# Product-key attention on one core: counted waits on VectorE in place of drains, and attention matmuls padded to 128 rows

### What does this kernel compute?

```python
h = concat([patches(x), txt], axis=1)                 # (64, 132, 64)
h = h + rwkv_attention(layernorm(h))                  # not touched
y = layernorm(h)
q = (y @ Wq).reshape(b, n, 8, 64) * 64 ** -0.5        # 8 heads
sim = einsum('bnhd,pkhd->pbnhk', y @ Wq_pk, pk_keys)  # two halves, 64 keys each
scores, idx = top_k(sim, 16)                          # of each half
score = scores[0][..., :, None] + scores[1][..., None, :]
final, at = top_k(score.reshape(..., 256), 16)        # 16 cells of a 64 x 64 table
w = softmax(final)
k = sum(w * keys_table[cells]); v = sum(w * values_table[cells])
attn = softmax(where(causal, q @ k.T, -max))          # 132 x 132 for each batch and head
h = h + (attn @ v) @ Wo
```

### What was edited?

1. VectorE: a semaphore `step` counts VectorE's own finished steps of `select`. Each drain becomes a wait until the step that wrote the input is counted; some steps are split into parts with waits of their own. A second semaphore, `summed`, does this for the weighted sums of the gathered rows. Both are reset at the end of each pass. In `attend` the last minimum of the row maxima moves from the slot 6 to the slot 7.
2. Attention and side scores: `yt`, `mh`, `wqs`, `kT`, `qT` and `ya` get 128 partitions, of which the lower 64 hold zeros, and the query takes 128 columns of weights. So these matmuls have 128 rows in place of 64.
3. The causal mask of a group of batches is written into PSUM first, by one bf16 matmul of 198 columns for each batch (zeros for the early half), and q·k is added to it.
4. V is loaded as 128 partitions x 66 (two DMAs of 264-byte rows) and turned by three transposes in place of six.

```diff
-        mh = sb("mh", [C, 2 * HEADS * NK])
-        later = sb("later", [HALF, HALF], bf16)
+        mh = sb("mh", [128, 2 * HEADS * NK])
+        later = sb("later", [HALF, 3, HALF], bf16)
...
-        yt = [sb(f"yt{p}", [C, BLK]) for p in range(2)]
-        wqs = sb("wqs", [C, HEADS, C])
+        yt = [sb(f"yt{p}", [128, BLK]) for p in range(2)]
+        wqs = sb("wqs", [128, (HEADS + 1) * C])
...
-        kT = sb("kT", [C, ATT])
-        vT = sb("vT", [C, ATT])
-        ya = sb("ya", [C, ATT])
-        qT = sb("qT", [C, ATT])
+        kT = sb("kT", [128, ATT])
+        vT = sb("vT", [128, NB, HALF])
+        ya = sb("ya", [128, ATT])
+        qT = sb("qT", [128, ATT])
...
+        def step(b, k, name, x=0):
+            size = [sum(n for _, n in STAGES[kind]) for kind, _ in PHASES]
+            names = [n for n, _ in STAGES[PHASES[k][0]]]
+            ahead = sum(n for _, n in STAGES[PHASES[k][0]][:names.index(name)])
+            return b * sum(size) + sum(size[:k]) + ahead + x + 1
...
-                sp.dma_start(vT[:], page[C:2 * C, bass.ds(col, ATT)]).then_inc(d_att, 16)
+                    halves = page[C:2 * C, bass.ds(col, ATT)].rearrange("c (b a u) -> c b a u", a=2, u=HALF)
+                    for a in range(2):
+                        sp.dma_start(vT[a * C:a * C + C], halves[:, :, a, :]).then_inc(d_att, 16)
...
-                    nc.tensor.matmul(Bk[0:C, 0:ATT], wqs[:, head(kind, x), :], ya[:], start=True, stop=True).then_inc(s["q_ps"], 1)
+                    h = head(kind, x)
+                    nc.tensor.matmul(Bk[:, 0:ATT], wqs[:, h * C:(h + 2) * C], ya[:], start=True, stop=True).then_inc(s["q_ps"], 1)
...
-                    for k in range(2 * NB):
-                        last = nc.tensor.transpose(Ck[0:HALF, k * C:(k + 1) * C], vT[:, k * HALF:(k + 1) * HALF], ident[0:C, 0:C])
+                    for b in range(NB):
+                        last = nc.tensor.transpose(Ck[0:HALF, 2 * b * C:2 * (b + 1) * C], vT[:, b, :], ident[:])
...
-                    for b in ((0, 1), (2,))[half]:
-                        dst, at = (Bk, b * 198) if b < 2 else (Ck, 0)
-                        for a, (lo, wide) in enumerate(((at, HALF), (at + HALF, T))):
-                            nc.tensor.matmul(dst[0:HALF, lo:lo + wide], qT[:, b * T + a * HALF:b * T + a * HALF + HALF],
-                                             kT[:, b * T:b * T + wide], start=True, stop=False)
-                            last = nc.tensor.matmul(dst[0:HALF, lo + wide - HALF:lo + wide], ident_b[0:HALF, 0:HALF], later[:],
-                                                    start=False, stop=True)
+                    dst, batches = ((Bk, (0, 1)), (Ck, (2,)))[half]
+                    many = len(batches)
+                    mask = later[:].rearrange("p a t -> p (a t)").unsqueeze(1).broadcast_to([HALF, many, 198])
+                    nc.tensor.matmul(dst[0:HALF, 0:many * 198].rearrange("p (b t) -> p b t", b=many), ident_b[0:HALF, 0:HALF], mask,
+                                     start=True, stop=False)
+                    for y, b in enumerate(batches):
+                        for a, (lo, wide) in enumerate(((y * 198, HALF), (y * 198 + HALF, T))):
+                            last = nc.tensor.matmul(dst[0:HALF, lo:lo + wide], qT[:, b * T + a * HALF:b * T + a * HALF + HALF],
+                                                    kT[:, b * T:b * T + wide], start=False, stop=(y == many - 1 and a == 1))
...
+                def after_step(name, y=0):
+                    dve.wait_ge(s["step"], step(b, k, name, y))
...
                 if sub in (7, 9):
-                    dve.drain()
                     y = (sub - 7) // 2
                     for t in range(TILES):
-                        nc.vector.match_replace((cand1, cand2)[y][:, t, :], best[:, t, 8 * y:8 * y + 8], (cand, cand1)[y][:, t, :], LOWEST)
+                        if t < 2:
+                            after_step(("best", "best2")[y], 2 * t)
+                        nc.vector.match_replace((cand1, cand2)[y][:, t, :], best[:, t, 8 * y:8 * y + 8], (cand, cand1)[y][:, t, :],
+                                                LOWEST).then_inc(s["step"], 1)
...
                 if sub == 17:
-                    dve.drain()
-                    nc.vector.tensor_tensor(near2[:], near4[:, :, :, 0:2], near4[:, :, :, 2:4], ALU.min)
+                    after_step("near4")
+                    nc.vector.tensor_tensor(near2[:], near4[:, :, :, 0:2], near4[:, :, :, 2:4], ALU.min).then_inc(s["step"], 1)
...
                 for r in ((4,), (8, 12))[half]:
-                    if r > 4:
-                        dve.drain()
                     for y in range(4):
+                        if r > 4 and y % 2 == 0:
+                            dve.wait_ge(s["summed"], 8 * (3 * g + t) + r - 8 + y + 2)
                         last = nc.vector.scalar_tensor_tensor(out=part[t][:, y, :], in0=rows[t][:, r + y, :], scalar=share[j][:, t, r + y:r + y + 1],
                                                               in1=part[t][:, y, :], op0=ALU.mult, op1=ALU.add)
+                        if r < 12:
+                            last.then_inc(s["summed"], 1)
...
+                dve.drain()
+                dve.wait_ge(s["step"], step(2, 2, "near4"))
+                dve.wait_ge(s["summed"], 48 * NG)
+                dve.sem_clear(s["step"])
+                dve.sem_clear(s["summed"])
+                dve.sem_inc(s["step"], step(0, 2, "near4"))
```

More of the change, by code:

```diff
@@ L33 @@
 WEIGH = (6, 23, 39, 54, 71, 86, 108, 123, 136)
+COMMON = (("top", 6), ("cut", 6), ("top2", 6), ("cand", 1), ("idx2", 1), ("best", 3))
+AFTER = (("cand1", 3), ("best2", 3), ("cand2", 3), ("picked", 1))
+STAGES = {"d": COMMON + AFTER + (("place", 1), ("key", 1), ("near", 3), ("shift", 1), ("near8", 3), ("near4", 1), ("near2", 1)),
+          "g": COMMON + (("bits", 1),) + AFTER + (("cells", 1), ("packed", 1), ("chosen", 1), ("six", 6), ("rest", 6), ("six2", 6),
+                                                   ("high", 1), ("weight", 1), ("g_total", 1), ("g_inv", 1))}
 EPS = 1e-5
@@ L256, in _ @@
             one_where_zero(ident_b[:], [[-1, 128]], 0)
-            pool.affine_select(out=later[:], in_=later[:], compare_op=ALU.is_ge, fill=MASKED, base=0,
-                               pattern=[[-1, HALF]], channel_multiplier=1)
+            for part in (0, 2):
+                pool.affine_select(out=later[:, part, :], in_=later[:, part, :], compare_op=ALU.is_ge, fill=MASKED, base=0,
+                                   pattern=[[-1, HALF]], channel_multiplier=1)
             pool.drain().then_inc(s_const, 1)
@@ L445, in _ @@
             nc.vector.memset(zeros[:], 0.0).then_inc(s_zero, 1)
+            nc.vector.memset(mh[C:128, :], 0.0)
             for u in both:
@@ L579, in main @@
                  "q_ps", "q_sb", "v_ps", "v_sb", "negmax", "att_exp", "ln_sums", "inv_sums", "pt0", "pt0_sb",
-                 "pt1", "pt1_sb", "pv", "o_sb"]
+                 "pt1", "pt1_sb", "pv", "o_sb", "step", "summed", "negmax2"]
         s = {n: sem("m_" + n) for n in names}
@@ L585, in main @@
         d_yt = [sem(f"d_yt{p}") for p in range(2)]
+        padded = sem("m_padded")
         d_pairs = [sem(f"d_pairs{p}") for p in range(2)]
@@ L701, in load_attention @@
                     sp.wait_ge(s_sim[1], b * HEADS + k)
-                sp.dma_start(kT[:], page[0:C, bass.ds(col, ATT)]).then_inc(d_att, 16)
-                sp.dma_start(vT[:], page[C:2 * C, bass.ds(col, ATT)]).then_inc(d_att, 16)
-                sp.dma_start(ya[:], yT_d[:, bass.ds(col, ATT)]).then_inc(d_att, 16)
+                sp.dma_start(kT[0:C, :], page[0:C, bass.ds(col, ATT)]).then_inc(d_att, 16)
+                sp.dma_start(ya[0:C, :], yT_d[:, bass.ds(col, ATT)]).then_inc(d_att, 16)
+                with nc.allow_non_contiguous_dma(reason="rows of 264 bytes"):
+                    halves = page[C:2 * C, bass.ds(col, ATT)].rearrange("c (b a u) -> c b a u", a=2, u=HALF)
+                    for a in range(2):
+                        sp.dma_start(vT[a * C:a * C + C], halves[:, :, a, :]).then_inc(d_att, 16)
             def store_o(i, b, k):
@@ L770, in _ @@
             store_kv(NBLK // 2, 0)
-            sp.wait_ge(d_att, 48 * (NBLK * HEADS + 1))
+            sp.wait_ge(d_att, 64 * (NBLK * HEADS + 1))
             for k in range(3):
@@ L907, in _ @@
             pe.sem_inc(s["turned_rows"], 3)
+            pe.wait_ge(padded, 1)
             side_scores(0, 0, 0)
@@ L1085, in select @@
                     for t, a in SIX:
-                        nc.vector.max(val[:, t, a, 0:8], Sk[:, t, a, :])
+                        nc.vector.max(val[:, t, a, 0:8], Sk[:, t, a, :]).then_inc(s["step"], 1)
                 if sub in (1, 2):
-                    if sub == 1:
-                        dve.drain()
+                    after_step("top", 3 * sub - 1)
                     for t, a in SIX[3 * sub - 3:3 * sub]:
```

(131 more changed lines are left out.)

17 lines of the change are left out of this document (8 added, 9 removed).

### Where does the old version spend its time?

The page is one execution under the profiler, slowest core; times in us unless marked ns, Lnnn a source line. Parts: engine busy times, 40 slices in busy tenths (PEclk is TensorE's granted clock), DMA queues, the critical chain, the costliest instruction groups (busy, mean ns, idle before and its releaser), DMA issues. The chain is left out here.

```text
span 5971.7 us, 117833 instructions
## 1 busy us (share of the span) xinstructions
PE 5421.9 (91%) x28374; PEld 3314.9 (56%) x28374; DVE 5011.5 (84%) x22531; ACT 3083.5 (52%) x7946; POOL 3479.0 (58%) x3205
## 2 busy tenths in 40 slices
PE   5548999999999999999999999999999999999978
PEld 3434555555555555555555555555555555555547
DVE  4569988998988988889899899888988989989960
ACT  2324555555555555555555555555555555555540
POOL 0006676576665665667657666666566675765720
PEclk7558999999999999999999999999999999999985
DMA  3015555655555556555555565555555655556535
GB/s 85 16 47 144 151 156 142 162 152 148 154 151 146 155 147 164 149 154 150 149 148 153 151 161 152 148 154 147 151 152 151 157 147 151 156 141 161 154 99 147
DMA packets 465131, 851.31 MB, mean 143 GB/s; under 512 B 146349, under 2 KB 339825, under 8 KB 450225
## 3 DMA queue, kind: packets, MB, share of 16 engines
q1 hardware_dynamic: 363057, 635.60, 40.2%
q0 software_dynamic: 101376, 207.82, 13.7%
HBM read 726.37 MB, written 79.00 MB: 135 GB/s over the span
## 5 line engine op out<-in xcount | busy, mean ns | idle before, releaser
L791 POOL DMA_INDIRECT rows<-tabg,row_of x3168 | 3466.0, 1094 | 2235.9 <-issue 1391.6
L902 PE MATMUL bank<-wt,tbl 128*128 128x384 f32 x7044 | 2882.8, 491 | 0.0
L1058 ACT ACTIVATE wt<-bank 128x384 f32<-128x384 f32 x3520 | 1726.9, 491 | 2052.2 <-PE bank L930 1977.7
L902 PEld LDWEIGHTS bank<-wt,tbl 128*128 128x128 f32 x7044 | 1252.8, 192 | 241.7 <-ACT wt L1058 8.5
L926 PE MATMUL bank<-pairs,sel_score 128*128 128x384 f16 x3520 | 1164.2, 331 | 32.5 <-issue 27.9
L930 PE MATMUL bank<-drop,out 128*128 128x384 f16 x3520 | 1154.6, 328 | 8.9 <-DVE drop L1244 8.9
L1244 DVE TENSOR_TENSOR drop<-rep 128x1536 f16<-128x1536 f16 x882 | 833.8, 945 | 23.6 <-issue 14.3
L1231 DVE SCALAR_TENSOR_TENSOR part<-rows,share,part 128x128 f32<-128x128 f32 x2376 | 674.2, 345 | 57.4 <-ACT part L1028 27.9
L926 PEld LDWEIGHTS bank<-pairs,sel_score 128*128 128x128 f16 x3520 | 364.0, 103 | 436.9 <-ACT wt L1058 88.4
L930 PEld LDWEIGHTS bank<-drop,out 128*128 128x128 f16 x3520 | 348.5, 99 | 429.5 <-issue 402.2
L865 PE MATMUL bank<-kT,qT 64*66 64x66 f32 (+1 forms) x2148 | 422.1, 278 | 4.0 <-ACT qT L998 2.0
(11 more groups left out here) (179 smaller groups left out, 6790.7 us busy)
## 6 DMA issues: line engine op xcount, KB each, us to landing
tbl<-in_table SPq DMA_DIRECT2D x448, 512.0 KB, 4.2
rep<-rk_d SPq DMA_DIRECT2D x444, 384.0 KB
rows<-tabg,row_of POOLq DMA_INDIRECT x3168
pairs<-split SPq DMA_DIRECT2D x888, 48.0 KB
rep<-rk_d SPq DMA_DIRECT2D x444, 48.0 KB
kv_d<-kv_s SPq DMA_DIRECT2D x111, 192.0 KB, 2.4
kT<-kv_d SPq DMA_DIRECT2D x180, 99.0 KB
vT<-kv_d SPq DMA_DIRECT2D x180, 99.0 KB
```

What stands on the lines that cost most here:

```text
L791: pool.indirect_dma_start(rows[t][:, r, :], None, tabg[x], bass.IndirectOffsetOnAxis(ap=row_of[x][:, t, r:r + 1], axis=0)).then_inc(d_rows ...
L902: last = nc.tensor.matmul(kv_b[p][:, 0:BLK], tbl[p][:, c, :], wt[c % 4][:], start=(c == 0), stop=(c == CHUNKS - 1))
L1058: nc.scalar.activation(wt[c % 4][:], score_b[c % 3][:, 0:BLK], ACT.Exp).then_inc(s["probs"], 1)
```

### How long did it take before?

| | us |
|---|---|
| median of 3 runs (lowest to highest) | 5975.34 (5970.73 to 5975.89) |
| profiled execution, time / span | 5973.39 / 5971.7 |
| TensorE matmul busy | 5421.9 (91% of the span) |
| VectorE busy | 5011.5 (84%) |
| GpSimd busy | 3479.0 (58%) |
| ScalarE busy | 3083.5 (52%) |

### Faster or slower?

Change in run time: +0.57%.

| | before | after |
|---|---|---|
| median, us (lowest to highest, runs) | 5973.03 (5969.52 to 5975.89, 4) | 6007.24 (6004.44 to 6009.31, 4) |
| ratio, 95% interval | 1 | 1.0057 [1.0044, 1.0069] |
| profiled execution, time / span, us | 5973.39 / 5971.7 | 6009.31 / 6007.6 |
| TensorE / VectorE busy, us | 5421.9 / 5011.5 | 5134.1 / 4739.9 |
| GpSimd busy, us | 3479.0 | 4018.8 |

What follows compares the result with a forecast made beforehand. TensorE was taken to bound the loop, with VectorE at little slack after the change; 28.05 us a task in place of 30.0, 1.95 us less over 176 tasks, gives 343 us off, so 5630 us, range 5535 to 5730.

Steps and rivals of the forecast that it cites:

- the sum itself: Main loop: 28.05 us a task, from VectorE's floor and imperfect overlap; 1.95 us less over 176 tasks gives 343 us.
- TensorE bounds the main loop.: In the 5100 us stretch TensorE is busy 4848 us, VectorE 4559; a task takes 30.0 us, 28.5 of it TensorE work.
- The padding saves 1.9 us a task.: TensorE's attention groups: first mask and q·k from 1.84 to about 1.0 us, four others lose 0.4, 0.2, 0.2, 0.25.
- Waits free half of the drains' time: VectorE: about 19 drains a task, about 0.09 us each, make 1.7 us; half should go.
- VectorE's floor is near 27.8 us a task: VectorE in the main loop: 26.8 us of work a task plus remaining drain time, near 27.8 us.
- The way to slower: waits that cost more than drains.: VectorE: 28 own-step waits a task at 0.15 us make 31.0 us a task, kernel about 6150 us; slower 0.05.

### Why was the prediction wrong?

The prediction was 5630 us; 6007.24 us was measured, 0.57% slower than before. **Main cause: with VectorE's drains gone, GpSimd's indirect gathers grew from 1094 to 1264 ns each, and late rows held the loop.** ScalarE, which had not waited for gathered rows, waited 440 us for them, and every engine stood in line behind it. With all of the change kept, but only 12 of the 16 rows of each token gathered, ScalarE waited for none and the kernel took 5598.3 us: 409 us less than with the whole change, 375 us less than before. With the counted waits alone, TensorE's part as before, it took 6054.6 us, with gathers of 1252 ns; with the padding alone and VectorE's drains put back, 5954.5 us, with gathers of 1080 ns. Putting back no more than two drains in the sums of the gathered rows, with the rest of the change kept, gave 5802.3 us.

The step that failed is the sum itself: it weighed TensorE against VectorE (26.6 and 26.8 us a task), took 28.05 us a task from them, and put GpSimd at nothing. What was measured is 242.3 us for a block of 384 tokens with its eight attention tasks, 30.3 us a task, set by GpSimd. GpSimd was 58% busy before, but it worked in three gather groups of 66.8 us in a block of 240.7 us, waiting for row numbers from VectorE, which came only behind the sums of the rows gathered last. Only 39.8 us a block were free; the longer groups took 24.6 us (three times 8.2), and the waiting shrank to 17.2 us. And the drains were priced as idle time of VectorE alone (about 0.09 us each), though they also kept the sums from holding up gathers: of the gathers that begin under the second or third four sums of a tile, 3 of 238 were late by over 0.2 us before, 174 of 189 after. Why a drain does this stays open.

On the contention itself the Trainium skill, "SBUF — State Buffer", section "Who interferes with whom", states that a VectorE instruction with two SBUF inputs contends with a GpSimd instruction that reads SBUF. The traces agree in part: after the change a gather of 3.50 us began its last 0.94 us, the length of an undisturbed one, just as an unbroken run of eight sums and a mask ended. But the same sums with drains between them left 304 of 350 gathers on time, which that sentence does not explain. That a shared read interface is the place no run here shows.

Point by point:

- *"TensorE bounds the main loop."* It did not alone. With the padding but VectorE's drains put back the time fell only to 5954.5 us, and TensorE's waits for two of VectorE's results grew from 183 to 475 us. With the counted waits, the old matmuls and 12 of 16 rows it was 5820.6 us, 155 us below the kernel before with the same TensorE work. VectorE, with its drains, paced the kernel before; a TensorE busy 95% of the stretch, with overlapping records and modelled ends, was close behind.
- *The padding saves 1.9 us a task.* Right in kind, a little small: 2.2 us on TensorE. The first mask and q·k group went from 1.84 to 0.86 us.
- *Waits free half of the drains' time; VectorE's floor is near 27.8 us a task.* Too little freed. The idle time ahead of the waits was 0.0 us at the steps read, and VectorE's busy time, which the sum held at 26.8 us a task, fell to 25.2 (4263.5 us over 169 tasks). The 27.8 is not quite its own sum either: 26.8 and half of 1.7 make 27.7. So it is in part luck that the kernel with 12 of 16 rows, at 5598.3 us, came within 32 us of the forecast: VectorE had no such floor there, being busy 25.3 of 28.0 us a task (600 to 5000 us: 3970.8 us over 157 tasks). The Trainium skill, "VectorE: DVE Perf Modes", section "The DRAIN you can't avoid", says of a chain of eight copies that a semaphore after each costs nothing extra. The 0.0 us ahead of 105 waiting steps agrees.
- *The way to slower: waits that cost more than drains.* The right side, the wrong mechanism: the idle time ahead of the 105 steps read was 0.0 us, and the time went into waiting for GpSimd's rows.

Neither part of the change alone was worth much (5954.5 us for the padding, 6054.6 us for the waits): padding needs VectorE out of the way, and counted waits in place of drains bring GpSimd in the way.

### What carries over to other kernels?

Before speeding up two engines, ask what a third gets done during their pauses, and give a moderately busy engine its real slack: the time between its last result and its next input, not one minus its busy share. A wait can be worth keeping: 396 drains of about 0.1 us, put back in the middle of long runs of operations that read two SBUF inputs, bought 205 us here. Where an engine is called the bound by its busy share, look for a second one just behind it, since taking away the work of one alone may give almost nothing.

### What did the runs show of the hardware?

GpSimd's indirect gather takes 0.94 us undisturbed and up to 3.87 us after the change. Of the gathers that begin while VectorE is inside an unbroken run of operations with two SBUF inputs, 1058 of 1537 are late by over 0.2 us, of the others 47 of 1631. In 74% of the late ones the point 0.94 us ahead of the gather's end lies within 0.15 us of a run's end (11% of random points do).

A one-input operation, 0.08 us from its start to the next, ahead of the second and third four sums of the gathered rows is not the same as a drain there: the kernel took 5917.8 against 5802.3 us, and of the gathers that begin under these sums 126 of 186 were late, against 46 of 350.

A wait of TensorE can cost more than its length. PE's timeline of the changed kernel and, in the second fence, the windows view of PE (length, busy us, granted clock, DMA share, GB/s):

```profile
2007.79 0.48 PE L848 MATMUL bank<-ident,rank 128*128 128x128 f16 x3 [4.33 <-DVE rank L1205]
...
2008.89 0.53 PE L948 MATMUL bank<-pairs,sel_score 128*128 128x384 f16 x1
2009.21 0.53 PE L952 MATMUL bank<-drop,out 128*128 128x384 f16 x1
```

```profile
2007.00:2013.00 6.00, 5.19 (x22) 0.52 0.28 77
2014.00:2020.00 6.00, 5.87 (x30) 1.00 0.90 200
```

After 4.33 us of waiting the granted clock is 0.52, about its 1.2 GHz level, and a 384-column f16 matmul takes 0.32 us from start to start (2008.89 to 2009.21) in place of 0.16; a few us later it is at 1.00 again. Over the span the mean granted clock was 0.914 after and 0.938 before.
